# Moving the steps of a layer norm and a gated feed-forward inside a software-pipelined attention loop

**Profiler page.** How to read it: one execution, slowest core, us unless ns; L and a number is a source line. 1 busy time by engine, 2 the same in 40 slices (tenths; PEclk the granted TensorE clock), 3 DMA queues, 4 the chain that set the end, 5 groups by cost and what they waited for, 6 DMA issues and landing times. The chain is left out here.

```text
span 5536.3 us, 113951 instructions
## 1 busy us (share of the span) xinstructions
PE 4922.0 (89%) x35252; PEld 2611.8 (47%) x35252; DVE 4178.5 (75%) x7419; ACT 3398.7 (61%) x5714; POOL 3976.2 (72%) x3460
## 2 busy tenths in 40 slices
PE   7887799999999999999999989999999996888799
PEld 2333355555555555555555555555555552333243
DVE  6998677777777777777777777777777773999665
ACT  5654566666666666666666666666666664665333
POOL 6998677777777777777777777777777771999400
PEclk8988899999999999999999999999999997999899
DMA  2322533344333343334333343334433331323100
GB/s 85 88 85 73 132 88 99 92 101 104 89 94 97 95 104 93 90 96 103 99 90 93 98 100 101 94 88 100 103 96 94 91 92 31 88 86 87 53 6 9
DMA packets 335450, 485.79 MB, mean 88 GB/s; under 512 B 105048, under 2 KB 112716, under 8 KB 335060
## 3 DMA queue, kind: packets, MB, share of 16 engines
q1 hardware_dynamic: 335316, 484.44, 33.9%
HBM read 107.81 MB, written 3.15 MB: 20 GB/s over the span
## 5 line engine op out<-in xcount | busy, mean ns | idle before, releaser
L1476 POOL TENSOR_TENSOR at_qn<-at_t,at_rn 128x512 f32<-128x512 f32 x768 | 961.1, 1272 | 261.7 <-DMA at_qk<-at_qn 174.1
L1483 POOL TENSOR_TENSOR at_pr<-at_pr,at_rden 128x384 f32<-128x384 f32 x768 | 630.5, 826 | 373.4 <-DVE at_rden L1360 369.1
L1219 ACT ACTIVATE at_pr<-at_sc 128x384 f32<-128x384 f32 x768 | 397.5, 523 | 719.1 <-DVE at_sc L1341 718.5
L1457 POOL TENSOR_TENSOR at_sq<-at_sq 128x512 f32<-128x512 f32 x384 | 487.0, 1268 | 379.6 <-ACT at_sq L1201 379.6
L691 POOL TENSOR_TENSOR s_hc<-s_h,s_csb 128x512 f32<-128x512 f32 x512 | 635.7, 1276 | 46.9 <-DVE s_h L594 33.7
L1337 DVE TENSOR_REDUCE at_mx<-at_bank_s 128x4 f32<-128x384 f32 x768 | 423.6, 552 | 260.1 <-PE at_bank_s L1050 260.1
L471 ACT ACTIVATE s_bank_d<-s_delta,s_decay 128x512 f32<-128x512 f32 x512 | 350.8, 689 | 396.0 <-DVE s_h L594 385.8
L1060 PEld LDWEIGHTS at_bank_t<-ident,at_pr 128*96 128x96 f32 x3072 | 346.5, 128 | 521.4 <-issue 507.8
L1050 PE MATMUL at_bank_s<-at_qk 64*64 64x96 f32 x12288 | 590.4, 246 | 0.0
L317 PE MATMUL s_bank_y<-s_hc,ident 128*128 128x512 f32 x1024 | 533.2, 647 | 45.4 <-DVE s_y L550 32.8
L1050 PEld LDWEIGHTS at_bank_s<-at_qk 64*64 64x64 f32 x12288 | 517.9, 133 | 70.5 <-issue 70.5
(11 more groups left out here) (184 smaller groups left out, 9641.4 us busy)
## 6 DMA issues: line engine op xcount, KB each, us to landing
at_qk<-at_qn SPq DMA_DIRECT2D x1536, 128.0 KB, 2.4
at_vals<-at_vtok SPq DMA_DIRECT2D x384, 192.0 KB, 2.5
s_csb<-ssm_rows SPq DMA_DIRECT2D x256, 256.0 KB, 3.1
at_vals<-at_vtok SPq DMA_DIRECT2D x384, 128.0 KB, 2.5
at_vals<-at_vtok SPq DMA_DIRECT2D x288, 64.0 KB, 2.1
s_bsb<-ssm_rows SPq DMA_DIRECT2D x64, 256.0 KB, 4.3
at_xs<-xT SPq DMA_DIRECT2D x48, 128.0 KB, 2.3
at_w_qk<-in_at_w_qkv SPq DMA_DIRECT2D x96, 64.0 KB, 2.1
```

The source lines that it names most:

```text
L1457: pool.tensor_tensor(sq[:, 0, :], sq[:, 0, :], sq[:, 1, :], ALU.add).then_inc(sqadd_ready.sem, 1)
L1476: pool.tensor_tensor(qn[:, j, half, :], t[:, j, 2 * half, :], rn[:, :], ALU.mult)\
L1483: pool.tensor_tensor(p3, p3, rden[:, f, :].unsqueeze(2).to_broadcast([P, HALF, KB]), ALU.mult)\
```

**Old kernel.**

| | before |
|---|---|
| measured, median of three | 5535.27 us |
| profiled execution: its time / its span | 5538.08 us / 5536.3 us |
| TensorE matmul (PE) busy | 4922.0 us, 89% |
| VectorE (DVE) busy | 4178.5 us, 75% |
| ScalarE (ACT) busy | 3398.7 us, 61% |
| GpSimd (POOL) busy | 3976.2 us, 72% |
| mean granted TensorE clock | 0.951 of full speed |
| first to last mean matmul of the 48 passes | 689.1 us to 4600.8 us |

**Reference program.**

```python
for i in range(DEPTH):          # 6
    x = attn_layer(shift_tokens(x), Wqkv[i], q_scale[i], k_scale[i], Wo[i]) + x
    x = ffn_layer(shift_tokens(x), ln_g[i], ln_b[i], W1[i], b1[i], W2[i], b2[i]) + x

def ffn_layer(x, g, bln, W1, b1, W2, b2):
    mu = x.mean(-1, keepdims=True)
    var = ((x - mu) ** 2).mean(-1, keepdims=True)
    xn = (x - mu) / jnp.sqrt(var + 1e-05) * g + bln
    hg = xn @ W1 + b1
    a, gate = jnp.split(hg, 2, -1)          # 341 channels each
    return a * jax.nn.gelu(gate, approximate=False) @ W2 + b2
```

**Modification.** In the feed-forward of the sequence before, the mean matmul moves from slot 4 to slot 5, both at the end; the variance matmul from the end of slot 5 to slot 6 behind the projection; subtraction and square follow to the head of slot 6, and the inverse deviation behind the second turned copy of slot 6. Scale and bias move from the middle of slot 6 to the head of slot 7. The three gate matmuls, which stood at the end of slot 6 (two) and in slot 7 (one), stand in a row in slot 7, in bank_f, bank_o and bank_n; their three gelus stand in a row ahead of the second turned copy. The copy of mixed pair p out of bank_o, which stood at the head of the next slot, stands between the two exponentials of its own slot. On VectorE, slot 7's first denominator stands ahead of the first gated product, and the second gated product stands at the head of the next slot 0.

```diff
+        gate_banks = (bank_f, bank_o, bank_n)
...
                 if h == SLOTS - 1 and prev:
-                    pe.wait_ge(gate_ready.sem, gate_ready.at(it - 1, 2))
+                    pe.wait_ge(gate_ready.sem, gate_ready.at(it - 1, HT))
                 pe.matmul(bank_n[:, :], heads[:, :], sq[:, 0, :], start=True, stop=True).then_inc(n_ready.sem, 1)
...
+                if f == 0 and p == 3 and prev:          # in mix
+                    pe.wait_ge(gate_ready.sem, gate_ready.at(it - 1, 2))
...
                 if i == 1 and cur:                       # in gate_up
+                    pe.wait_ge(o_copied.sem, o_copied.at(it, 3))
+                if i == 2 and cur:
                     pe.wait_ge(v_copied.sem, v_copied.at(it, 2 * V_TILES))
                     pe.wait_ge(guarded.sem, guarded.at(it, SLOTS - 1))
-                if i == 2:
-                    pe.wait_ge(gate_ready.sem, gate_ready.at(ft, 1))
                 c = 341 + i * HID
-                bank = bank_n if i == 1 else bank_f
+                bank = gate_banks[i]
...
# TensorE, extra(it, h, e, ...)
-                if prev and h == 5 and e == 2:
-                    variance(it - 1)
+                    if h == 5 and e == 2:
+                        mean(it - 1)
...
-                    if h == 4 and e == 2:
-                        mean(it - 1)
-                    if h == 6 and e == 2:
-                        gate_up(it - 1, 0, it, cur)
-                        gate_up(it - 1, 1, it, cur)
-                    if h == 7:
-                        if e == 0:
-                            gate_up(it - 1, 2, it, cur)
-                        else:
-                            linear_up(it - 1, e - 1)
+                    if h == 6 and e == 0:
+                        variance(it - 1)
+                    if h == 7 and e == 0:
+                        for i in range(HT):
+                            gate_up(it - 1, i, it, cur)
+                    if h == 7 and e > 0:
+                        linear_up(it - 1, e - 1)
...
# ScalarE, body
-                    if mixed and h < 7:
-                        copy_mixed(it, h - 5, prev)
-                    if h == 5 and prev:
+                    if h == 6 and prev:
                         center_square(it - 1)
-                    if h == 6 and prev:
-                        inverse_deviation(it - 1)
-                    if gelus:
-                        act.preload_act_table_set(GELU_SET)
-                        gelu(it - 1, 0)
...
                     if 0 in v:
                         copy_values(it, v[0])
+                    if gelus:
+                        act.preload_act_table_set(GELU_SET)
+                        for i in range(HT):
+                            gelu(it - 1, i)
                     if turned:
                         copy_turned(it, h - 4, 1)
                     if gelus:
-                        gelu(it - 1, 1)
-                        gelu(it - 1, 2)
                         act.preload_act_table_set(EXP_LN_SET)
+                    if h == 6 and prev:
+                        inverse_deviation(it - 1)
                     if scored:
                         exponential(it, h - 3, 0)
-                    if mixed and h == 6:
+                    if turned:
                         copy_mixed(it, h - 4, prev)
...
# VectorE, body
-                    if prev and h == 5:
+                    if prev2 and h == 0:
+                        gated(it - 2, 1)
+                    if prev and h == 6:
                         subtract_mean(it - 1)
+                    if prev and h == 7:
+                        scale_normed(it - 1)
+                        add_bias(it - 1)
...
                     if scored:
                         center(it, h - 3, 0)
-                    if prev and h == 6:
-                        scale_normed(it - 1)
-                        add_bias(it - 1)
-                    if scored:
                         center(it, h - 3, 1)
-                    if scored and h < 7:
                         denominator(it, h - 3, 0)
                     if masked_next:
                         lay_mask(it, h - 2, 0)
                     if prev and h == 7:
                         gated(it - 1, 0)
-                    if scored and h == 7:
-                        denominator(it, h - 3, 0)
                     if scored:
                         denominator(it, h - 3, 1)
                     if masked_next:
                         lay_mask(it, h - 2, 1)
-                    if prev and h == 7:
-                        gated(it - 1, 1)
```

More of the change, by code:

```diff
@@ L1062, in turn, with mix @@
                 mm.then_inc(pt_ready.sem, 1)
-            def mix(it, p, f):
+            def mix(it, p, f, prev):
                 s = 2 * p + f
@@ L1133, in extra @@
             def extra(it, h, e, cur, prev, prev2):
-                if prev and h == 4 and e == 0:
-                    attention_out(it, 6)
-                    attention_out(it, 7)
-                if prev and h == 5 and e == 2:
-                    variance(it - 1)
+                if prev:
+                    if h == 4 and e == 0:
+                        attention_out(it, 6)
+                        attention_out(it, 7)
+                    if h == 5 and e == 2:
+                        mean(it - 1)
                 if cur and e in V_AT.get(h, {}):
@@ L1175, in body @@
                     if turned:
-                        mix(it, h - 4, 0)
-                        mix(it, h - 4, 1)
+                        mix(it, h - 4, 0, prev)
+                        mix(it, h - 4, 1, prev)
                     extra(it, h, 1, cur, prev, prev2)
@@ L1260, in body @@
                 for h in range(SLOTS):
-                    mixed = prev if h < 5 else cur
                     turned = prev if h < 4 else cur
```

**Outcome.** Change in run time: -4.7%.

The changed kernel takes 5275.67 us (median of four runs, 5273.74 to 5277.26) against 5535.3 us before: a ratio of 0.9532, 95% interval 0.9516 to 0.9549, or 260 us less. The attention phase has 48 passes, so that is 5.4 us a pass. The mean matmuls (start of the first record of each) stand 83.2 us apart before (689.09 to 4599.81 us, 47 steps) and 77.6 us after (696.83 to 4343.50 us).

The account below looks back on a forecast made before the run. TensorE was taken to set the pace, busy nearly without a gap in each slot. Per pass 3.9 + 3.0 + 1.9 - 2.1 = 6.7 us, over 48 passes 322 us, hence 5213 us, between 5150 and 5310.

Parts of the forecast that it names:

- The mean matmul's wait for the shifted copy: End of slot 4: asking for the mean a slot later takes away its stall of 3.9 us a pass.
- The half clock behind that wait: After the mean's stall: clock at 0.50 for 6.1 us, some 3.0 us lost; the change should keep full speed.
- The gate matmuls' two old waits: End of slot 6: 0.80 us for normed input, 1.10 us for norm bank, both covered behind slot 7's projections.
- New waits of 2.1 us in slot 7: Slot 7: second mix waits 0.6 us, second linear matmul about 1.5 us, 2.1 us of new waits.
- the second mix: Slot 7: waits 0.6 us, as turned probabilities are copied only behind a 1.28 us table load and three gelus.
- the second linear matmul: Slot 7: waits about 1.5 us; exponentials start later and the first denominator precedes the first gated product on VectorE.
- The sum: Per pass: 3.9 + 3.0 + 1.9 - 2.1 = 6.7 us; over 48 passes 322 us.
- The rival with a slower kernel: Slot 7: TensorE stalls 5 us, half clock costs 3.0 more; about 5570 us; slower by over 0.2%: 0.04.
- the two named waits: Slot 7: the second mix's wait of 0.6 us and the second linear matmul's of about 1.5 us.

**Why the prediction was right, and which step of it failed.**

The time, the direction and the main mechanism were right: forecast 5213 us between 5150 and 5310, measured 5275.67. The gain was 5.4 us a pass and not 6.7, as one step failed and other terms had the wrong size; a part of their errors cancelled.

- **The mean matmul's wait for the shifted copy, 3.9 us a pass, goes: right, and it is the main cause.** Before the change TensorE waits 186.4 us in 48 passes for it, after it 3.8 us in one. With the mean matmul alone put back to slot 4 the changed kernel took 5621.25 us, 346 us more, which is more than the whole gain of 260 us; 183 us of it are this wait and about 118 us the half clock that goes with it. In the kernel before, merely issuing the copy ahead of eight other DMAs that held the queue for 5.19 us gave 5322.37 us, 213 us of gain.
- **The half clock behind that wait, 3.0 us a pass, goes too: right in kind, too large in size.** The 3.0 us were read from one pass, with a granted clock of 0.50 for 6.1 us behind the stall and projections of 1.91 us instead of 1.02. Over all 48 passes half clock costs 106 us there before the change, 2.2 us a pass, and 4 us after it. The Trainium skill (TensorE: Matmul & The Clock Gate, "Part 1: The HAM clock gate") says that the gate's two states are 1.2 and 2.4 GHz; the windows here, at 0.50 and 1.00, agree.
- **The gate matmuls' two old waits, 1.9 us, would be covered by the projections of slot 7: the step that failed.** The wait for the norm bank, 1.1 us, went, but the one for the normed input grew from 0.8 to 2.0 us a pass (40.6 to 97.9 us over 48). With two gate matmuls and their waits out of it, slot 6 shrank on TensorE from 11.9 to 7.9 us in the pass that was read, while VectorE, in order and without a gap, still had slot 6's denominators and mask to do until 1.9 us into slot 7. Only then came the scale (1.09 us) and the bias (1.37 to 1.57 us in 39 passes, 0.49 us in nine). That VectorE's list sets this stall is shown: with the bias left out it fell to 0.69 us. That the shorter slot 6 made it grow is read from the timelines.
- **New waits of 2.1 us in slot 7: too large, and one cost was left out.** Forecast were 0.6 us for the second mix and 1.5 us for the second linear matmul; they measured 0.14 and 0.81 us (6.8 and 38.8 us over 48). Not in the sum was that the stall for the normed input would halve the clock itself: in one pass 3.4 us at 0.50, 1.7 us lost, in 22 of 48 passes, so 0.7 us on average. With the bias left out the slow clock is seen in 1 of 48 passes, and the kernel took 5197.34 us.
- **The sum, again with what was measured over 48 passes:** 3.8 for the mean's stall, 2.1 for its half clock, 1.1 for the norm bank, 0.3 for the turned copy (34.1 to 18.2 us) and 0.2 for the gelu's bank; less 1.2 more for the normed input, 0.8 for the second linear matmul, 0.14 for the mix and 0.7 for the new half clock: 4.7 us a pass, against 5.4 measured. TensorE's busy time fell by 108 us, and half clock explains 69 of them. What the other 39 us, 0.8 us a pass, come from isn't shown.
- **Where it was luck:** the mean's half clock was forecast 0.9 us too high, the gate matmuls' waits 2.0 us too high, and the new half clock was missing. Against them stood the two named waits, which came out 1.15 us smaller than forecast, 0.5 us for the turned copy and the gelu's bank, and the 0.8 us whose source isn't shown.
- **The rival with a slower kernel** had a stall of 5 us in slot 7 that halves the clock. The stall was 2.0 us on average. The half clock came about, in under half of the passes and at 1.7 us each, too little to undo the gain. It had been set beside the sum when a part of it belonged in it.

**What to carry to other kernels.**

When a matmul waits for a DMA, look at what stands ahead of it in the issuing queue as well as at where the matmul stands: eight issues of 0.65 us each stood there here, and with the copy issued ahead of them the wait of 3.9 us a pass was gone. Price a stall with the half clock behind it, and count over all passes how often it comes and how long it lasts, as one pass says only that it can: 3.0 us in the pass that was read were 2.2 us on average. When work is moved out of a slot on the pacing engine, that slot gets shorter for it alone, and what an in-order helper engine still owes it can reach into the next slot, where others wait for it; slack read in the old timeline doesn't carry over.

**What the runs showed of the hardware.**

The addition of the bias, 128x512 in SBUF, takes 0.49 us or 1.37 to 1.57 us. Two passes of the changed kernel, VectorE and TensorE in slot 7, with GpSimd's multiplication beside them (start, us, engine, line, operation):

```profile
2188.93 1.09 DVE L1371 SCALAR_TENSOR_TENSOR at_xn<-at_cen,at_chan,at_rstd 128x512 f32<-128x512 f32 x1
2190.06 0.49 DVE L1376 TENSOR_SCALAR at_xn<-at_xn,at_chan 128x512 f32<-128x512 f32 x1
2190.24 2.68 POOL L1469 TENSOR_TENSOR at_qn<-at_t,at_rn 128x512 f32<-128x512 f32 x2 [0.77 <-DMA at_qk<-at_qn]
2190.69 1.08 PE L1116 MATMUL at_bank_f<-at_xn,at_w 128*114 128x512 f32 x2 [1.21 <-DVE at_xn L1376]
...
2657.63 2.67 POOL L1469 TENSOR_TENSOR at_qn<-at_t,at_rn 128x512 f32<-128x512 f32 x2 [0.43 <-DMA at_qk<-at_qn]
2657.77 1.40 DVE L1376 TENSOR_SCALAR at_xn<-at_xn,at_chan 128x512 f32<-128x512 f32 x1
```

Nine of the 48 passes have the short form. In the last pass no multiplication of GpSimd is near. In the other eight the bias starts at least 0.05 us ahead of it, and in seven of these the multiplication is what takes longer, 1.32 to 1.56 us instead of 1.26. In each of the 39 long passes the bias ends 0.28 us after the first of the two multiplications does (2658.89 and 2659.17 us in the pass above). In 34 of these the multiplication starts first, and in five it starts up to 0.03 us after the bias.

The Trainium skill (SBUF — State Buffer, "SBUF: two separate sides") says that VectorE and GpSimd share a pair of ports as an exclusive lock, for a VectorE operation in a two-port mode or with two SBUF inputs: whichever starts first has it for the whole instruction and the other is held up. Apart from those five passes the two forms fit that, provided that the bias, with one tile as its input, ran in a two-port mode, which no run here shows. No run here moved GpSimd's work alone, so that this is the cause rests on the timing. It matters for the stall ahead of the first gate matmul: it is 1.21 us in the eight passes in which the bias gets ahead of the multiplication, and 2.10 us or more in the other forty.

The half clock does not follow each stall of the same length. In the changed kernel it came behind 22 of the 40 stalls of 2.10 us or more ahead of the first gate matmul, and behind none of the eight of 1.21 us. With the mean back in slot 4 it came behind 43 of 47 of 2.09 us or more. What decided between equal stalls isn't shown.
